# A chunk of the first cross layer in two fp32r passes, and one bank of the second scaled in PSUM

### Which function is being tuned?

```python
x0 = xk = e                                  # (1024, 39, 16)
for W in (f0, f1, f2):                       # g = 39, 128, 128
    z = einsum('bfd,bgd->bfgd', x0, xk).reshape(b, f * g, d)
    xk = einsum('bpd,pm->bmd', z, W)         # 128 outputs
    outs.append(xk)
z = sum(concatenate(outs, axis=1), axis=-1)  # (1024, 384)
h = relu(concatenate([z, dense_ctx], 1) @ W_top1 + b_top1)
h = relu(h @ W_top2 + b_top2)
y = h @ W_top3
```

### Which lines change?

Chunk k = 1 is now the one that was last (k = 6): it holds the pairs at distances 6 and 13, 2 x 39 = 78 rows (its third 39 rows had zero weights), and the others follow behind it. ScalarE writes its high half, VectorE its low half; two DMAs on ScalarE's queue put the low half of one distance, then of the other, under the 78 high rows, so that each of two fp32r passes covers 117 rows (`rest`), with weights high in one and low in the other (`w0_rest`). The chunks of three passes are now k = 2, 3 and 4. Bank 2 of the second layer is scaled by ScalarE in place in PSUM, and VectorE adds it whole (128x512) onto the first four terms after bank 4; VectorE's multiply-adds go onto four terms instead of two. `dense_rows` now lies in `r2`. The slots move. "..." marks parts left out.

```diff
 ACT_BANKS = (0, 3, 5, 7)
+SHARED, ADD_AT = 2, 4
+SCALED_BANKS = tuple(sorted(ACT_BANKS + (SHARED,)))
-CHAINS = 2
+CHAINS = FB
-SPLIT = (1, 2, 3)
+SHIFT_OF = (0, KT - 1) + tuple(range(1, KT - 1))
+REST, SPLIT = 1, (2, 3, 4)
+KH = (SPT - 1) * F
-PRODUCTS = ((0, 2), (0, 4), (1, 2), (1, 7), (2, 3), (2, 5), (2, 7))
-HIGHS = ((0, 6), (1, 4), (1, 8))
-LOWS = ((0, 7), (1, 5), (1, 9))
-CIN1 = ((0, 6), (1, 1), (1, 8), (2, 6), (2, 9), (3, 2), (3, 4))
+PRODUCTS = ((0, 2), (0, 4), (0, 9), (1, 4), (2, 2), (2, 4), (3, 1))
+HIGHS = ((0, 6), (1, 2), (1, 6), (2, 5))
+LOWS = ((0, 7), (1, 6), (1, 8), (2, 7))
+MOVE_LOWS = ((0, 8), (1, 3))
+CIN1 = ((0, 6), (1, 3), (1, 9), (2, 1), (2, 4), (2, 8), (3, 1), (3, 4))
+CIN1_OF = (0, REST, 2, REST, 3, 5, 4, 6)
...
+        def move_rest(queue, i):
+            queue.dma_start(rest[KH:KR, :].bitcast(F32), prods_low[i * F:(i + 1) * F, 0, :].bitcast(F32)) \
+                .then_inc(s_rest, 16)
...
             def cin1(gf, n, first=False):
...
+                elif k == REST:
+                    pe.wait_ge(s_wrest, 32)
+                    pe.wait_ge(s_rest, (gf - 1) * 32 + half * 16 + 16)
+                    passes = ((w0_rest[:, half, :], rest[:, :]),)
...
             def scale(bt, u, q):
...
+                    y = ps[:, (BANKS * u + q) % RING, i * G:(i + 1) * G]
                     op = nc.scalar.activation(
-                        terms[:, u % 2, FB * ACT_BANKS.index(q) + i, :],
-                        ps[:, (BANKS * u + q) % RING, i * G:(i + 1) * G], ACT.Copy,
+                        y if q == SHARED else terms[:, u % 2, FB * ACT_BANKS.index(q) + i, :], y, ACT.Copy,
...
             def mac(bt, u, q):
...
-                    acc = terms[:, u % 2, n % CHAINS, :]
+                    acc = terms[:, u % 2, i, :]
...
+            def add_shared(bt, u):
+                dve.wait_ge(s_ya, bt * (STEPS * NA) + scaled_through(BANKS * u + SHARED) + CREDIT_A)
+                dve.wait_ge(s_mac, bt * (STEPS * MACS) + added_through(BANKS * u + ADD_AT) + CREDIT_MAC)
+                acc = terms[:, u % 2, 0:FB, :].rearrange("p t g -> p (t g)")
+                nc.vector.tensor_tensor(acc, ps[:, (BANKS * u + SHARED) % RING, :], acc, ALU.add).then_inc(s_mac, 1)
...
                     if q in DVE_BANKS:
                         mac(bt, u, q)
+                    if q == ADD_AT:
+                        add_shared(bt, u)
```

More of the change, by code:

```diff
@@ L62 @@
 ACT_BANKS = (0, 3, 5, 7)
-NA = len(ACT_BANKS)
-DVE_BANKS = tuple(q for q in range(BANKS) if q not in ACT_BANKS)
-MACS = sum(min(FB, F - FB * q) for q in DVE_BANKS)
-CHAINS = 2
-TERMS = NA * FB
+SHARED, ADD_AT = 2, 4
+SCALED_BANKS = tuple(sorted(ACT_BANKS + (SHARED,)))
+NA = len(SCALED_BANKS)
+DVE_BANKS = tuple(q for q in range(BANKS) if q not in SCALED_BANKS)
+DVE_ORDER = tuple(k for q in DVE_BANKS for k in ((q, SHARED) if q == ADD_AT else (q,)))
+DVE_OPS = {q: 1 if q == SHARED else min(FB, F - FB * q) for q in DVE_ORDER}
+MACS = sum(DVE_OPS.values())
+CHAINS = FB
+TERMS = len(ACT_BANKS) * FB
 W1_CHUNKS = 3
@@ L78 @@
 S3_AT = 5
-PRODUCTS = ((0, 2), (0, 4), (1, 2), (1, 7), (2, 3), (2, 5), (2, 7))
-HIGHS = ((0, 6), (1, 4), (1, 8))
-LOWS = ((0, 7), (1, 5), (1, 9))
-CIN1 = ((0, 6), (1, 1), (1, 8), (2, 6), (2, 9), (3, 2), (3, 4))
+PRODUCTS = ((0, 2), (0, 4), (0, 9), (1, 4), (2, 2), (2, 4), (3, 1))
[4 more added lines that the diff above has]
+CIN1_OF = (0, REST, 2, REST, 3, 5, 4, 6)
+SLOTS = len(CIN1)
+REST_SLOTS = tuple(n for n, k in enumerate(CIN1_OF) if k == REST)
 STORE_X1, SPLIT_X1 = (3, 4), (3, 5)
@@ L115, in pair_rows @@
     k, i, f = np.ogrid[:KT, :SPT, :F]
+    k = np.array(SHIFT_OF)[k]
     g, h = (f - KT * i) % F, (f + k) % F
@@ L147, in cin_tower @@
         prods_low = sb("prods_low", [KR, NS, GCOLS], F32R)
+        rest = sb("rest", [KR, GCOLS], F32R)
+        w0_rest = sb("w0_rest", [KR, 2, G], F32R)
         x1_high = sb("x1_high", [P, 2, GCOLS], F32R)
@@ L164, in cin_tower @@
         bt2 = sb("bt2", [P, H2 // P])
-        dense_rows = sb("dense_rows", [P, NBATCH, ROWS3])
         dense_t = sb("dense_t", [ROWS3, B], F32R)
@@ L170, in cin_tower @@
         w0_a, w0_b = (terms_flat[0:KR, i * KT * G:(i + 1) * KT * G] for i in range(2))
+        dense_rows = r2[:, 0:NBATCH * ROWS3].rearrange("p (c k) -> p c k", k=ROWS3)
         h1 = terms_flat[:, 0:2 * H1 // P * 512].rearrange("p (h c n) -> p h c n", h=2, c=H1 // P)
@@ L200, in cin_tower @@
         s_prod = sem("products_ready")
+        s_rest = sem("rest_lows_moved")
+        s_wrest = sem("w0_rest_moved")
         s_high = sem("product_highs_ready")
@@ L236, in cin_tower, with scaled_through, added_through @@
         CREDIT_A, CREDIT_MAC, CREDIT_X2, CREDIT_S3, CREDIT_S3E, CREDIT_R = NA, MACS, 2, 2, 1, 1
-        def banks_before(kind, n):
+        def scaled_through(n):
             t, q = divmod(n, BANKS)
-            return t * len(kind) + sum(1 for k in kind if k < q)
-        def macs_before(n):
+            return t * NA + sum(1 for k in SCALED_BANKS if k <= q)
+        def added_through(n):
             t, q = divmod(n, BANKS)
-            return t * MACS + sum(min(FB, F - FB * k) for k in DVE_BANKS if k < q)
+            return t * MACS + sum(DVE_OPS[k] for k in DVE_ORDER[:DVE_ORDER.index(q) + 1])
         def put(queue, bt, j):
@@ L271, in move_second @@
             at = j % GROUPS * GCOLS
-            queue.dma_start(prods[0:KR, k, :], x0_cols[k:k + KR, at:at + GCOLS]).then_inc(s_second[k - 1], 16)
+            row, n = SHIFT_OF[k], KH if k == REST else KR
+            queue.dma_start(prods[0:n, k, :], x0_cols[row:row + n, at:at + GCOLS]).then_inc(s_second[k - 1], 16)
+        def move_rest(queue, i):
+            queue.dma_start(rest[KH:KR, :].bitcast(F32), prods_low[i * F:(i + 1) * F, 0, :].bitcast(F32)) \
+                .then_inc(s_rest, 16)
         def prologue_then_batches(eng, step, prologue, tail):
@@ L329, in move_seconds @@
             def move_seconds(gf, j):
-                for k in range(1, KT):
-                    sp.wait_ge(s_cin1, gf * KT - KT + k + 1)
-                    move_second(sp, k, j)
+                for n in range(1, SLOTS):
+                    sp.wait_ge(s_cin1, gf * SLOTS - SLOTS + n + 1)
+                    if n != REST_SLOTS[0 if gf == 1 else 1]:
+                        move_second(sp, CIN1_OF[n], j)
             def next_cols(gf, j):
@@ L360, in _ @@
             next_cols(1, 1)
+            sp.wait_ge(s_w0l, 1)
+            for i in range(2):
+                sp.dma_start(w0_rest[KH:KR, i, :].bitcast(F32), w0_rest[i * F:(i + 1) * F, 0, :].bitcast(F32)) \
+                    .then_inc(s_wrest, 16)
             move_seconds(1, 1)
@@ L464, in turn_scalars, with cin1 @@
                 mm.then_inc(s_st, 1)
-            def cin1(gf, k, first=False):
+            def cin1(gf, n, first=False):
+                k, half = CIN1_OF[n], REST_SLOTS.index(n) if n in REST_SLOTS else 0
+                cols = slice(0, GCOLS)
                 if k == 0:
                     pe.wait_ge(s_scal, gf + 1)
-                if k in SPLIT and not first:
+                if k == REST and first:
+                    pe.wait_ge(s_prod, k + 1)
+                    cols = slice(half * 256, half * 256 + 256)
+                    passes = ((w0[0:KH, k, :], prods[0:KH, k, cols]),)
+                elif k == REST:
+                    pe.wait_ge(s_wrest, 32)
+                    pe.wait_ge(s_rest, (gf - 1) * 32 + half * 16 + 16)
+                    passes = ((w0_rest[:, half, :], rest[:, :]),)
+                elif k in SPLIT and not first:
                     i = SPLIT.index(k)
-                    pe.wait_ge(s_low, gf * NS - NS + i + 1)
+                    pe.wait_ge(s_low, (gf - 1) * (NS + 1) + i + 2)
+                    low = prods_low[:, (i + 1) % NS, :]
                     passes = ((w0_high[:, i, :], prods_high[:, i, :]), (w0_low[:, i, :], prods_high[:, i, :]),
-                              (w0_high[:, i, :], prods_low[:, i, :]))
+                              (w0_high[:, i, :], low))
                 else:
@@ L477, in cin1 @@
                     passes = ((w0[:, k, :], prods[0:KR, k, :]),)
-                for n, (w, x) in enumerate(passes):
-                    mm = nc.tensor.matmul(ps[:, X1_BANK, :], w, x, start=(k == 0 and n == 0),
-                                          stop=(k == KT - 1 and n == len(passes) - 1))
+                for i, (w, x) in enumerate(passes):
+                    mm = nc.tensor.matmul(ps[:, X1_BANK, cols], w, x, start=(k == 0 and i == 0),
+                                          stop=(n == SLOTS - 1 and i == len(passes) - 1))
                 mm.then_inc(s_cin1, 1)
@@ L487, in cin2 @@
                 if old % BANKS in ACT_BANKS:
-                    pe.wait_ge(s_ya, bt * (STEPS * NA) + banks_before(ACT_BANKS, old + 1) + CREDIT_A)
+                    pe.wait_ge(s_ya, bt * (STEPS * NA) + scaled_through(old) + CREDIT_A)
                 else:
-                    pe.wait_ge(s_mac, bt * (STEPS * MACS) + macs_before(old + 1) + CREDIT_MAC)
```

(59 more changed lines are left out.)

### What did one profiled run look like?

The page is one execution under the profiler, slowest core; times in us unless marked ns, Lnnn a source line. Parts: engine busy times, 40 slices in busy tenths (PEclk is TensorE's granted clock), DMA queues, the critical chain, the costliest instruction groups (busy, mean ns, idle before and its releaser), DMA issues.

```text
span 1280.3 us, 19891 instructions
## 1 busy us (share of the span) xinstructions
PE 1247.0 (97%) x5493; PEld 963.6 (75%) x5493; DVE 1038.5 (81%) x3346; ACT 751.1 (59%) x2422; POOL 951.5 (74%) x844
## 2 busy tenths in 40 slices
PE   1999999999999999999999999999999999999999
PEld 0677778777787778777787777877787777877765
DVE  4789896898868996889969888699978898788830
ACT  4456664666646665666646666466656666466641
POOL 6578886788868886788868888588867888675640
PEclk9999999999999999999999999999999999999999
DMA  7632222122212221122221222222221222111000
GB/s 174 180 102 61 66 69 61 45 54 68 62 57 69 68 60 40 50 61 68 69 54 38 68 61 66 61 68 61 53 48 51 66 69 68 47 44 50 1 1 1
DMA packets 121764, 78.69 MB, mean 61 GB/s; under 512 B 77436, under 2 KB 89826, under 8 KB 121652
## 3 DMA queue, kind: packets, MB, share of 16 engines
q1 hardware_dynamic: 107418, 73.69, 20.4%
q0 software_dynamic: 10240, 2.64, 2.4%
q10 hardware_dynamic: 3994, 1.09, 0.4%
HBM read 18.50 MB, written 2.63 MB: 16 GB/s over the span
## 4 chain that ended last, share of the span: by engine, by line
PE 97%; DMA 1%; POOL 1%; issue 0%; ACTq 0%; ACT 0%; DVE 0%; SPq 0%
PE ps L499 23%; PE ps L503 22%; PE ps L500 22%; PE ps L479 14%; PE ps L526 6%; PE ps L515 5%; PE ps L582 2%; PE ps L592 1%; PE ps L462 1%; POOL x_in L393 1%; DMA x_in<-in_tables,row_at 0%; PE ps L599 0%; ACTq L272 0%; DMA x_rows<-x_in 0%; DMA ids_now<-in_ids 0%
## 5 line engine op out<-in xcount | busy, mean ns | idle before, releaser
L823 DVE SCALAR_TENSOR_TENSOR terms<-ps,x_scal,terms 128x128 f32<-128x128 f32 x2944 | 805.7, 341 | 158.4 <-ACT terms L670 94.5
L670 ACT ACTIVATE terms<-ps,x_scal 128x128 f32<-128x128 f32 x2048 | 585.3, 369 | 370.4 <-PE ps L503 363.6
L417 POOL TENSOR_TENSOR terms<-terms 128x1024 f32<-128x1024 f32 (+2 forms) x384 | 577.4, 1504 | 178.5 <-DVE terms L823 156.3
L499 PE MATMUL ps<-w_high,x_high 128*128 128x512 f32 (+1 forms) x1280 | 581.7, 454 | 2.9 <-DVE x_low L801 2.9
L503 PE MATMUL ps<-w_high,x_low 128*128 128x512 f32 (+1 forms) x1280 | 496.1, 388 | 0.0
L500 PE MATMUL ps<-w_low,x_high 128*128 128x512 f32 (+1 forms) x1280 | 494.3, 386 | 0.0
L393 POOL DMA_INDIRECT x_in<-in_tables,row_at x320 | 305.2, 954 | 81.5 <-issue 65.1
L499 PEld LDWEIGHTS ps<-w_high,x_high 128*128 128x128 f32 x1280 | 240.6, 188 | 82.9 <-issue 20.6
L500 PEld LDWEIGHTS ps<-w_low,x_high 128*128 128x128 f32 x1280 | 241.1, 188 | 77.8 <-issue 29.8
L503 PEld LDWEIGHTS ps<-w_high,x_low 128*128 128x128 f32 x1280 | 240.1, 188 | 50.5
L479 PE MATMUL ps<-prods,w 117*128 117x512 f32 x262 | 136.1, 604 | 5.2 <-DVE prods L789 5.0
(11 more groups left out here) (48 smaller groups left out, 412.7 us busy)
## 6 DMA issues: line engine op xcount, KB each, us to landing
prods<-x_cols SPq DMA_DIRECT2D x189, 234.0 KB
x_cols<-x_rows SPq DMA_DIRECT2D x96, 78.0 KB
x_first<-x_cols SPq DMA_DIRECT2D x95, 78.0 KB
x_in<-in_tables,row_at POOLq DMA_INDIRECT x320
x_diag<-x_scal SPq DMA_DIRECT2D x256, 9.8 KB
x_rows<-x_in SPq DMA_DIRECT2D x32, 80.0 KB
s<-in_f SPq DMA_DIRECT2D x3, 832.0 KB, 11.6
wt<-in_W_top SPq DMA_DIRECT2D x1, 768.0 KB
```

The costliest lines, as they stand in the source:

```text
L417: nc.gpsimd.tensor_tensor(t[:, 0:n], t[:, 0:n], t[:, n:2 * n], ALU.add).then_inc(s_tree, 1)
L499: nc.tensor.matmul(y, x1_high[:, par, at:at + P], high, start=True, stop=False)
L670: op = nc.scalar.activation(terms[:, u % 2, FB * ACT_BANKS.index(q) + i, :], ps[:, (BANKS * u + q) % RING, i * G:(i + 1) * G], ACT.Copy, s ...
L823: nc.vector.scalar_tensor_tensor(out=acc, in0=y, scalar=x0, in1=acc, op0=ALU.mult, op1=ALU.add).then_inc(s_mac, 1)
```

### What were the times without the change?

| what | value |
|---|---|
| median of 3 runs | 1281.71 us (1281.46 to 1281.8) |
| the profiled execution's own time | 1282.15 us |
| its span | 1280.3 us |
| granted TensorE clock, share of full | 1.0 |
| TensorE (PE) busy | 1247.0 us, 97% |
| VectorE (DVE) busy | 1038.5 us, 81% |
| ScalarE (ACT) busy | 751.1 us, 59% |
| GpSimd (POOL) busy | 951.5 us, 74% |
| multiply-adds on VectorE, L823 | 2944, 805.7 us busy |
| scalings on ScalarE, L670 | 2048, 585.3 us busy |
| fp32 matmuls of `cin1`, L479 | 262 records, 136.1 us busy |

### What did the forecast say?

The prediction took TensorE to bound the kernel (97% of the chain that ended last). From 1281.7 us it took 11.5 for the two-pass chunk, added 2 for waits and 0.5 for the prologue: 1272.5 us, between 1267.5 and 1281.

### Did it help?

The kernel now needs 1.0% more time.

The kernel after takes 1294.59 us (median of 4 runs, 1294.05 to 1295.66), against 1281.76 us (1281.46 to 1282.13, 4 runs) before: a ratio of 1.0101, with a 95% interval of 1.0083 to 1.0118. It is 12.8 us slower, where 1272.5 us was forecast.

A forecast was written before the change was run, and what follows sets the result against it.

The forecast's parts named there:

- TensorE bounds the kernel and the two-pass chunk saves 0.37 us a group, 11.5 us: Chunk of two distances on TensorE: fp32 costs 0.85 us, two fp32r passes 0.48 us; 0.37 us saved in 31 groups.
- The balance of VectorE and ScalarE: VectorE swaps four multiply-adds (1.12 us) for one add (at most 0.68 us); ScalarE, 59% busy, has room for four more scalings.
- The wait at bank 7: Bank 2's ring slot frees after 1.8 us plus signals, against TensorE's 1.95 us; 0.1 us wait in tiles without a chunk there.
- The other chunks change order and place, not cost: The chunks other than that of two distances get new order and place, at no change in cost.
- The moved low half must land within about 3 us: The DMA move of the chunk's low half must land within about 3 us of issue; no term in the sum.
- The prologue's extra split costs about 0.5 us: An extra split in the prologue, before the steady state, adds about 0.5 us.
- The strongest way to slower: Whole add late every step behind a late ScalarE bank; TensorE waits 0.15 us in 128 steps, 19 us, 1290 us; slower: 0.08.

### Why was the prediction wrong?

The main cause of the slowdown is the order of VectorE's work: the whole add of bank 2 stands behind bank 4's multiply-adds, and the ring slot of bank 2, which bank 7 needs, is free only then. TensorE loses 0.37 us by it in tile 1 of an ordinary group, some 12 us in all. With the add put in front of bank 4's multiply-adds, and nothing else changed, the kernel took 1283.7 us instead of 1294.6. The bank change alone, put into the kernel before, made 1282.2 into 1294.8 us. Two smaller losses stand beside it: chunk 2 is asked for before VectorE has made its low half (7 us), and the moved low half comes late in group 1 (4.4 us, of 32 groups numbered from 0). Together they outweigh the 10.7 us that the two-pass chunk saves.

- **TensorE bounds the kernel and the two-pass chunk saves 0.37 us a group, 11.5 us: right in size.** With both VectorE waits taken away (the add in front, chunk 2 one bank later) the ordinary group fell from 35.29 to 34.94 us, and groups 2 to 30 from 1086.3 to 1075.6 us, 10.7 us for 29 groups. The time was then 1276.9 us, where 1272.5 had been forecast for the change as it stands; the first two groups, 5.2 us longer than before, hold the difference.
- **The balance of VectorE and ScalarE, neither on the path by its sum: right, and beside the point.** VectorE's busy time fell from 1038.5 to 1014.2 us, and ScalarE's rose to 885.2 us of 1293.9. With ScalarE just as busy (881 us), the kernel with the add in front and chunk 2 one bank later took 1276.9 us.
- **The wait at bank 7, "0.1 us, some 2 us in all": this is the term that was mis-sized.** The place was right, the tiles with no chunk in that stretch, which is tile 1, and so was the room, put at 1.95 us: from bank 5's start to bank 7's due start 701.83 - 699.91 = 1.92 us. VectorE's part was put at 1.8 us and some signals. It was 2.18 us: 0.20 until VectorE has bank 4, 1.13 for the multiply-adds, 0.10 until the add starts, 0.69 for it, 0.06 back to TensorE. And 0.11 us more goes as the first pass after a wait is slow. That is 0.37 us instead of 0.1. The last group, which has no chunks at all, waits in four tiles, 1.5 us, which the sum did not have. And 0.1 us in 31 groups would have been 3 us and not 2. In all it was some 12 us.
- **"The other chunks change order and place, not cost": this step failed.** The new slots run chunk 2 right behind bank 9 of tile 1, and VectorE is done with its low half 0.14 us after TensorE could have begun; with the way back and the slow first pass 0.3 us are lost. With those three passes one bank later, and nothing else changed, the kernel took 1287.5 us, 7.1 us less. The wait is not a child of the whole add: with bank 2 left on VectorE it was still there, and the two-pass chunk alone gained just 0.8 us (1281.4 against 1282.2 us, a ratio of 0.9981 to 1.0000).
- **"The moved low half must land within about 3 us": named, and not priced.** In ordinary groups its first part is used 3.1 us after its issue; in groups 2 to 30 TensorE waited for such a move once, 0.3 us. In group 1 it took 5.1 us, and with the slower clock right behind the wait that group grew by 4.4 us. Group 0 grew by 1.5 us, but 1.7 us with the bank change alone, which has no such move. With both VectorE waits taken away and the load of the third layer's and the MLP's weights (4.0 MB) issued two groups later, groups 0 and 1 were at 36.0 and 35.2 us (36.3 and 35.4 before the change), and group 2 waited 1.7 us instead. The page of the profile has an 80 KB move in 2.4 us in the median. The Trainium skill, "DMA: Bandwidth & Descriptors", section on the anatomy of one DMA, gives a fixed 2.0 us and the bytes at 436 GB/s for moves issued by GpSimd, an estimate of 2.2 us for these 78 KB; group 1's 5.1 us is well over that, with the DMA engines at 70%.
- **"The prologue's extra split costs about 0.5 us": not shown.** The profile has 0.5 us more up to the first ring bank, but with the same prologue other profiles had from 0.1 us less to 1.0 us more than before, and no run took the split out.
- **The strongest way to slower**, TensorE waiting 0.15 us for the whole add in all 128 steps behind a late ScalarE bank, 1290 us, was the right mechanism with the wrong releaser: a late whole add, but behind bank 4's multiply-adds and not behind ScalarE, and 0.37 us in a quarter of the steps instead of 0.15 us in all. Any slowdown had been given a chance of 0.08.

The sum closes. In the profiles the difference is 13.5 us: 0.5 before the ring starts, 1.5 and 4.4 in groups 0 and 1, 1.5 in the last, and in groups 2 to 30 a saving of 10.7 us against 16.3 us of waits (1091.9 - 1075.6), 5.6 us net. Of the 16.3 us, 7.0 went when chunk 2 alone was moved one bank later (1084.8), and the other 9.3 are the whole add's.

### What carries over to other kernels?

When a reader of a ring of buffers is moved behind other work on the same engine, add up that whole stretch for the position with the least other work between, hand-overs included, and compare it with the time until the slot is asked for: here 0.36 us of hand-overs on 1.8 us of work turned a margin of 0.1 us into a wait of 0.26 us, and with the slow first pass behind it into a loss of 12 us in all. An engine that is busy 78% of the time can still be late at one place in each period; the busy share does not show it, start-to-start times by slot do. And when slots are moved, each piece's last producer is to be checked at its new place, as two such waits can lie so close that removing one leaves the other standing.

### What did the runs show of the hardware?

- A matmul behind a wait costs more than the wait: its start to the next one's is 0.34 us instead of 0.23, both at bank 7 and at chunk 2. The Trainium skill, "TensorE: Matmul & The Clock Gate", in its part on what each phase is for, says that TensorE pulls weight loads ahead of running matmuls. The trace agrees: weight loads are busy for 961 us beside 1252 us of matmuls. The wait in tile 1 is booked on the weight load (28 times 0.52 us), so this load did not run under the matmul before it. That this alone makes the 0.11 us was argued, not tried.
- On VectorE an add of a whole bank, 128x512, takes 0.69 us; the same 512 columns as four multiply-adds take 1.13 us. The product over 78 partitions takes as long (0.68 us) as over 117.
- After TensorE had stood still for 2.83 us its granted clock fell from 1.0 to the lower level (0.43 us from pass to pass instead of 0.23), and the three ring banks and the s3 sum right behind took 1.6 us more than in other groups (94.27 to 98.49 in 4.22 us, against 2.63).
